# Store semaphores, row length of a weight load, convolution lag and place of column sums in an eight-core S4 and expert kernel

### What does this kernel compute?

```python
# layer 1: layernorm, then a causal convolution along the last axis (4096) with one S4 kernel K
z = layernorm(x)
y = irfft(rfft(z, n=2*L) * rfft(K, n=2*L), n=2*L)[..., :L]
x = x + (y + D[0] * z)
# layer 2: layernorm, then a mixture of 64 rank-16 experts, top 16
z = layernorm(x)
scores = z @ Wr.T                                  # 64 per row
G = softmax over the top 16, 0 elsewhere
h = einsum('nd,krd->nkr', z, A)                    # 1024 per row
x = x + 2 * einsum('nkr,kdr->nd', h * G[:, :, None], B)
```

### What does the change do?

Five edits. There are 16 store semaphores in place of 4, so a store waits for the one sixteen before it. B's pieces 4 to 7 are loaded by two DMAs each, with rows of 1024 float32 in place of 2048. The convolution of group 1 runs 7 chunks behind the outputs of group 0 in place of 5, so 7 chunks are left to pass 1, with 3 blocks of h before each in place of 4. Column sums of A's blocks 0 to 7 go into setup rounds 10 to 17, one each, blocks 8 to 15 behind them, and the convolution of group 0 keeps the last 16 blocks, at other chunks. Piece 0 of A is issued when the second token load has landed, the others as before on the third; and three matmuls that only warm TensorE are added in the setup.

```diff
-NSTO = 4
+NSTO = 16
-LAG = [5] + [2] * (NG - 1)
+LAG = [7] + [2] * (NG - 1)
...
         done(mm(bank(3, 0, 2), onesf.ap()[0:64, :], wk.ap()[0:64, 28:30]), "sum")
+        warm(3)
...
             if k >= 12:
                 tensor_xn_unit(t, k - 12)
-        t.wait_ge(x_ev, 16)
-        tensor_colsums(t, 0, 2)
+            if k >= 10:
+                t.wait_ge(x_ev, 16)
+                tensor_colsums(t, k - 10, k - 9)
+        tensor_colsums(t, 8, 10)
...
-        tensor_colsums(t, 2, 4)
+        tensor_colsums(t, 10, 12)
...
-        tensor_colsums(t, 4, 8)
+        tensor_colsums(t, 12, 16)
...
     def tensor_colsums(t, lo, hi):
-        t.wait_ge(atd[lo // 4], 16)
+        if lo % 4 == 0:
+            t.wait_ge(atd[lo // 4], 16)
...
         if g == 0 and c % 2 == 0:
-            t.wait_ge(btd[c // 2], 16)
+            t.wait_ge(btd[c // 2], 32 if c >= 8 else 16)
...
-            if c >= 2 and c % 2 == 0 and c < 14:
-                tensor_colsums(t, 2 * c + 4, 2 * c + 8)
+            if c in (5, 7, 9, 11):
+                tensor_colsums(t, 2 * c + 6, 2 * c + 10)
...
-                    step = 8 if g > 1 else 4
+                    step = 8 if g > 1 else 3
...
+    def gpsimd_short(p, dst, src, sems, q, home):
+        for h in range(2):
+            p.dma_start(out=dst.ap()[:, 4096 * home:4096 * (home + 1)].rearrange("p (d j) -> p d j", d=2)
+                        [:, :, 1024 * h:1024 * (h + 1)],
+                        in_=bass.AP(src, 2 * q * 262144 + 1024 * h, [[2048, 128], [262144, 2], [1, 1024]])
+                        ).then_inc(sems[q], 16)
...
     def prog_gpsimd(p):
+        p.wait_ge(tk0[1], 16)
+        gpsimd_weights(p, At_sb, at_in, atd, 0, 0)
         p.wait_ge(tk0[2], 16)
-        for q in range(4):
+        for q in range(1, 4):
             gpsimd_weights(p, At_sb, at_in, atd, q, q)
...
         for q in range(4, 6):
-            gpsimd_weights(p, Bt_sb, bt_in, btd, q, bt_home(q))
+            gpsimd_short(p, Bt_sb, bt_in, btd, q, bt_home(q))
```

More of the change, by code:

```diff
@@ L1074, in prog_gpsimd @@
         p.wait_ge(btd[0], 16)
-        gpsimd_weights(p, Bt_sb, bt_in, btd, 6, bt_home(6))
+        gpsimd_short(p, Bt_sb, bt_in, btd, 6, bt_home(6))
         gpsimd_xn(p, NC + 2)
         p.wait_ge(btd[1], 16)
-        gpsimd_weights(p, Bt_sb, bt_in, btd, 7, bt_home(7))
+        gpsimd_short(p, Bt_sb, bt_in, btd, 7, bt_home(7))
         for n in range(NC + 3, NCK):
```

### Where does the old version spend its time?

One profiled execution on the slowest core, in us unless ns is written; L12 is line 12 of the kernel. 1 busy time (PEld: TensorE's weight loads), 2 busy tenths in 40 slices (PEclk: granted clock), 3 DMA queues, 4 the chain that ended last, 5 costly groups with the idle time before them and its releaser, 6 DMA issues.

```text
span 721.2 us, 15302 instructions; the slowest of 8 cores (707.6 to 721.2 us)
## 1 busy us (share of the span) xinstructions
PE 674.2 (93%) x5081; PEld 483.8 (67%) x5081; DVE 369.2 (51%) x788; ACT 171.5 (24%) x399; POOL 320.1 (44%) x267
## 2 busy tenths in 40 slices
PE   6899899649999989998999999999999999999988
PEld 3766567537658846786658755886668765885577
DVE  4753575135564655456464655465455646451433
ACT  3622313014132311222131311232131302231100
POOL 0470144167074825386064826385246807481000
PEclk9999999959999999999999999999999999999999
DMA  8999999998307870298307970389008930560023
GB/s 229 207 170 166 317 172 171 217 263 245 101 1 209 260 233 1 80 275 229 121 1 224 268 211 1 110 269 301 24 30 255 280 140 0 178 200 20 1 88 147
DMA packets 54764, 115.64 MB, mean 160 GB/s; under 512 B 6112, under 2 KB 6432, under 8 KB 53536
## 3 DMA queue, kind: packets, MB, share of 16 engines
q1 hardware_dynamic: 31904, 64.33, 32.0%
q0 software_dynamic: 4352, 16.78, 14.4%
q10 hardware_dynamic: 18432, 33.56, 12.3%
HBM read 97.87 MB, written 33.55 MB: 182 GB/s over the span
## 4 chain that ended last, share of the span: by engine, by line
PE 71%; DMA 19%; DVE 5%; issue 4%; SPq 1%; ACT 1%; DVEq 0%; ACTq 0%
PE B L757 30%; PE B L798 18%; DMA y_out<-ring 9%; DMA tokst<-u_tok 9%; PE B L769 6%; PE B L700 2%; PE B L611 2%; DVE ring L467 2%; PE B L737 1%; PE B L730 1%; PE B L742 1%; PE B L731 1%; PE B L732 1%; PE B L741 1%; PE B L781 1%
## 5 line engine op out<-in xcount | busy, mean ns | idle before, releaser
L1014 POOL TENSOR_TENSOR xm<-ring,MbRb 128x512 f32<-128x512 f32 x112 | 146.3, 1306 | 245.3 <-ACT MbRb L866 119.5
L798 PE MATMUL B<-HT,Bt_sb 128*128 128x256 bf16 x2048 | 237.9, 275 | 0.9 <-ACT HT L903 0.9
L757 PE MATMUL B<-At_sb,X1B 128*128 128x512 bf16 x1024 | 232.0, 380 | 5.3 <-DVE ring L467 3.4
L798 PEld LDWEIGHTS B<-HT,Bt_sb 128*128 128x128 bf16 x2048 | 201.6, 99 | 27.6 <-issue 2.7
L757 PEld LDWEIGHTS B<-At_sb,X1B 128*128 128x128 bf16 x1024 | 98.9, 98 | 117.4 <-issue 11.1
L1016 POOL TENSOR_TENSOR xnr<-xm,MbRb 128x512 bf16<-128x512 f32 x112 | 146.4, 1308 | 16.1
L467 DVE SCALAR_TENSOR_TENSOR ring<-B,ring 128x512 f32<-128x512 f32 x128 | 87.5, 684 | 80.1 <-PE B L798 80.1
L301 DVE BATCH_NORM_STATS2 bns<-tokst 128x6 f32<-128x512 f32 x96 | 66.1, 692 | 118.5 <-DMA tokst<-u_tok 118.0
L878 ACT CAST X1B<-ring 128x512 bf16<-128x512 f32 x128 | 77.1, 619 | 136.6 <-DVE ring L463 136.6
L463 DVE TENSOR_TENSOR ring<-ring,B 128x512 f32<-128x512 f32 x128 | 85.2, 679 | 33.2 <-PE B L742 32.3
L874 ACT CAST state<-B 128x256 bf16<-128x256 f32 x120 | 44.4, 370 | 150.3 <-DMA y_out<-ring 71.2
(11 more groups left out here) (168 smaller groups left out, 485.7 us busy)
## 6 DMA issues: line engine op xcount, KB each, us to landing
y_out<-ring ACTq DMA_DIRECT2D x128, 256.0 KB, 5.1
ring<-u_in SPq DMA_DIRECT2D x112, 256.0 KB, 5.3
tokst<-u_tok SPq DMA_DIRECT2D x96, 256.0 KB, 5.9
At_sb<-at_in POOLq DMA_DIRECT2D x8, 1024.0 KB, 21.5
Bt_sb<-bt_in POOLq DMA_DIRECT2D x8, 1024.0 KB, 29.4
TOK<-u_tok SPq DMA_DIRECT2D x4, 1024.0 KB, 12.2
TK<-u_tok SPq DMA_DIRECT2D x4, 1024.0 KB, 12.3
wrst<-wrt_in SPq DMA_DIRECT2D x1, 1056.0 KB, 19.3
```

What stands on the lines that cost most here:

```text
L757: m = t.matmul(bank(4 + k), x1b_tile(d, ti), At_sb.ap()[:, d * 1024 + 512 * half:d * 1024 + 512 * (half + 1)], start=(d == 0), stop=(d == ...
L798: m = t.matmul(bank(out_bank(n), GT * b, GT * (b + 1)), Bt_sb.ap()[:, 128 * w:128 * (w + 1)], HT.ap()[:, GT * kr:GT * (kr + 1)], start=(kr ...
L1014: p.tensor_tensor(halves(xm.ap()), halves(slot(n)), MEANB, ALU.subtract).then_inc(g_xm, 1)
```

### How fast was the old version?

| | before |
|---|---|
| time, median of 3 runs | 717.37 us (716.48 to 788.68) |
| profiled execution, its own time | 722.71 us |
| span of its slowest core (core 6) | 721.2 us (cores: 707.6 to 721.2) |
| TensorE busy | 674.2 us, 93% of the span |
| VectorE, ScalarE, GpSimd busy | 369.2, 171.5, 320.1 us |
| software queue (A and B), share of 16 DMA engines | 14.4% of the span |
| y_out stores, issue to landing, median | 5.1 us |
| chain that ended last | PE 71%, DMA 19%, DVE 5%, issue 4% |

### What was expected?

Bounds: full DMA in the opening; TensorE waiting for DMA in the first output stretch, through stores and a token load. 717.4 - 7 (that stretch) - 2 (opening) - 1 (later passes) = about 707 us, range 698 to 716.

### Faster or slower?

The edit cost 0.69% of the run time.

The changed kernel is slightly slower: 723.99 us median against 717.47 us, ratio 1.0069, 95% interval 1.0041 to 1.0098. In a few executions of any kernel the cores of a die show a lower clock and the time is longer; every ratio here leaves these out, while the medians hold all. The forecast was 707 us, with a range of 698 to 716.

A forecast was written before the change was run, and what follows sets the result against it.

The forecast's parts named there:

- Shorter rows should give stores and loads more turns: First output stretch: shorter rows of B should give stores and loads more turns at DMA; no separate size given.
- the way to the other side: B's upper pieces land after output 8 wants them; 10 us waits plus 7 us not gained give about 720 us.
- The first token about 8 us earlier, so 8 of the 18 us: 130 to 160 us: TensorE loses 15.0 us idle, about 3 to clock; some 8 regained, less 1 for two more convolutions.
- In the opening I count 2: Opening: eight of A's blocks leave the full conv stretch, 3.5 us of matmuls; counted as 2, being also DMA-full.
- Later passes give 1: Later passes: 1 us more gained where ScalarE no longer waits for stores.
- DMA stays near full: Caveat to the first-token gain: DMA stays near full until 178 us, with shares of 1.03 and 0.91.
- the bytes are the same: Caveat to the first-token gain: the change leaves the bytes the same, and tokens still come behind store 4.

### Why was the prediction wrong?

**The main cause of the loss: the short rows.** The changed kernel takes 1.0069 times the kernel before. With B's upper pieces put back into long rows and all else of the change kept, the ratio is 1.0007 (0.9971 to 1.0043); with the short rows alone in the kernel before it is 1.0056 (1.0025 to 1.0088). They double the packets of those pieces, 272 for each half where a whole piece had 272. The software queue's descriptors have 2048 bytes a partition, and when they are full GpSimd stands inside the issue: 2.14 and 7.78 us ahead of second halves, with no wait in the program there. Behind the last half is a chunk to normalise, and TensorE stood 10.7 us for it from 118 us on. With 2560 bytes for the descriptors the stand was gone, at most 0.6 us on any core, but the time was not won back: the ratio was 1.0087. Two DMAs a piece with long rows (4416 packets in all, 5440 with short rows, 4352 before) never showed it. So the short rows account for some 4 us, most of the measured loss of 0.69%; the rest of the distance to the forecast are gains that did not come, told below.

The Trainium skill, "DMA: Bandwidth & Descriptors", section "SWDGE vs HWDGE vs iDMA", says that GpSimd writes these descriptors into rings in SBUF. The traces agree: the stand depends on the rows and on the bytes set aside. The section "Terms" of that page gives 16 bytes a descriptor. An estimate from it, if each counted packet takes one descriptor, which no run shows: 2048 bytes hold 128, and at 272 / 16 = 17 packets an engine for a long piece or a short half, seven of them fit and an eighth does not; the kernel before has at most six such loads issued and not landed, the changed kernel could have ten (two pieces and eight halves) at its last issue.

**"Shorter rows should give stores and loads more turns": a gain that did not come.** The other side of it did. When the space was large enough, the slowest load of B took 49.2 us to land in place of 37.0 with long rows, TensorE waited 10.9 us for B, and the ratio was 1.0087 (1.0049 to 1.0124). Stores landed no sooner there: a median of 19.2 us for those issued from 118 to 150 us on core 0, 16.6 with long rows. In the changed kernel itself they took 8.0 us, 9.5 before, but TensorE's stand had put them off: the first went out at 135.35 us, 126.34 before, on the same core. The forecast had priced late B only as the way to the other side, at 720 us, and had not seen that late B strikes through GpSimd's order first.

**"The first token about 8 us earlier, so 8 of the 18 us": the step that failed.** The chain of waits had been read rightly, store 4, then a token load, then VectorE and the output banks. But it was taken for a chain of fixed latencies that starts sooner if its first link does, and of the 8 us only 3, for an earlier store 4, had a reason. With 16 semaphores and the lag of seven alone store 4 did go out sooner, 6.9 us behind store 0 in place of 9.7. Yet the first token load went out at 147.9 us, 148.8 before (medians of the cores): 0.9 us came of the 8. The ratio was 1.0018 (0.9987 to 1.0048). A store issued sooner took longer to land: with long rows and the rest of the change the median store of the stretch took 16.6 us, 9.5 before. The DMA engines, near full before (a share of 1.03 and 0.91 from 130 to 145 and to 160 us on core 6), hardly moved more: from 118 to 150 us a median over the cores of 6.9 MB before, 7.2 MB with the semaphores and the lag alone and 7.0 MB with long rows and all else. Even with three token loads moved ahead of the refills, so that VectorE had its first token at 147.68 us, 9 us sooner than without that edit, its fourth came at 163.53 us, and the ratio was 1.0038 (1.0007 to 1.0069). TensorE's waits from 118 to 190 us, median of the cores, were 16.1 us before, 14.7 with the semaphores and the lag alone, 16.7 with the token loads moved, 19.5 with long rows and all else, 18.9 in the changed kernel and 21.2 with more room for descriptors, under changing names: GpSimd's chunk, ScalarE's state, VectorE's bank, B. That the bytes bound the stretch fits these numbers up to 178 us but is not shown by itself: from 178 to 190 us the DMA share was only 0.61 to 0.78 before and 0.33 to 0.50 after.

**"In the opening I count 2": about 1 came, and it did not last.** The eight cores reached the scores of group 0 at a mean of 94.6 us over three profiled executions with the opening as before, and of 93.4 us over five with the new one; no core was later than 95.4 us, where the latest had been 99.0. No run changed the opening alone. The kernel before itself suggests why this does not reach the end. The chain of waits has the scores of group 0 and of group 1 at these times, first on core 0, then on core 1:

```profile
98.51 5.73 PE B L769 x64
...
190.38 5.33 PE B L769 x64
```

```profile
93.48 5.33 PE B L769 x64
...
191.76 5.33 PE B L769 x64
```

Core 0 is 5 us later at the first and 1.4 us earlier at the second; from 118 to 190 us its TensorE waited 8.9 us and that of core 1 16.1 us. Over the eight cores the spread shrinks from 7.1 us at the first scores to 3.1 us at the second. The rule is not strict: in the changed kernel it grows from 4.1 to 5.6 us. In the opening itself the column sums in the setup rounds met pieces of A that had not landed (TensorE waited 1.4 to 3.8 us for them on seven of eight cores), against 3.5 us of matmuls taken out of the convolution.

**"Later passes give 1": not settled.** From the scores of group 1 to those of group 7 the median of the cores went from 468.7 to 464.1 us in the profiled executions, but of the other five runs with 16 semaphores four had 464.9 to 467.2 and the one with more descriptor room 474.1, and the kernel before with short rows alone had 466.8, so one execution does not settle a gain of 1 us.

The forecast of 10 us less was thus made up mainly of 7 us for a wait in a stretch where DMA was near full, taken for time to be had. The doubt was there in the forecast ("DMA stays near full", "the bytes are the same") and should have set the main term near zero. It called late B the strongest way to the other side and gave some 720 us for it; the measured 724 came by another path, GpSimd's stand.

### What carries over to other kernels?

Where DMA engines are near full through a stretch and the bytes due in it are the same, a wait removed on one engine can come back under another name, as it did here in three runs; count a gain first for bytes that leave the stretch or cost less. Cores of one kernel that enter the stretch at different times and leave it together are a hint of this before any experiment. And before a software-queue load is cut into shorter rows, count its descriptors against the space set aside, and look at what stands behind the issue in GpSimd's order.

### What did the runs show of the hardware that was not expected?

- A DMA issue on GpSimd took 0.71 to 0.77 us, but up to 9.0 us of stand came ahead of it in the changed kernel, shown as idle time put down to "issue"; with 2560 in place of 2048 bytes for descriptors it was at most 0.6 us.
- Halving the rows from 2048 to 1024 elements (packets of 4 KB to 2 KB in bf16) made a byte in the software queue 5% dearer on core 0 and 10% in the median of the cores, yet with room for the descriptors the slowest load took 12 us longer to land (49.2 us in place of 37.0).
- With more stores in flight together in the DMA-full stretch, each took longer (16.6 us median, 9.5 before, on core 0), and the load that waits for the fifth went out no sooner (148.9 us, 148.8 before, medians of the cores).
